# One tanh a step over both output halves, in one PSUM bank, in a recurrence behind a state-space layer

## The diff under test

Both halves of a part's recurrence sums lie side by side in one PSUM bank (columns 0 to 127 and 128 to 255), and h is laid out with the halves next to each other within a step. One ScalarE instruction of 128x32 takes the tanh of both. TensorE signals it once, after the last matmul of the step; the step's matmuls keep their order, and their two waits become one, ahead of the first. GpSimd's add and VectorE's prefill wait on the one semaphore. Of the 16 matmuls on zeros at the start, every other one no longer starts a bank.

```diff
--- before.py
+++ after.py
@@ -87,13 +87,14 @@
         state = sb("state", [P, BH, STEPS + 1])
         y = sb("y", [P, STEPS, BH])
         x1 = sb("x1", [P, 2, 2, HCOLS])
-        h = sb("h", [P, 2, STEPS, B])
+        h = sb("h", [P, STEPS, 2, B])
         out_sb = sb("out_sb", [P, OUT_RING, 2, HCOLS])
 
         BANK = 512
         psum = ctx.enter_context(nc.psum_tensor("psum", [P, 8 * BANK], FP32))
         banks = [psum[:, q * BANK:(q + 1) * BANK] for q in range(8)]
-        rec_ps = [banks[0:2], banks[2:4]]
+        rec_ps = [[bank[:, m * HCOLS:(m + 1) * HCOLS] for m in range(2)] for bank in (banks[0], banks[2])]
+        rec_both = [banks[0][:, 0:2 * HCOLS], banks[2][:, 0:2 * HCOLS]]
         conv_ps = [bank[:, 0:COLS].rearrange("p (j n) -> p j n", j=2) for bank in banks[4:6]]
         z_ps, x1_ps = banks[6:8]
 
@@ -130,8 +131,8 @@
         output_ready = sem("output_ready")
         x1_ready = sem("x1_ready")
         prefilled = [sem(f"prefilled{p}") for p in range(2)]
-        mm_ready = [sem(f"mm_ready{m}") for m in range(2)]
-        h_ready = [sem(f"h_ready{m}") for m in range(2)]
+        mm_ready = sem("mm_ready")
+        h_ready = sem("h_ready")
         out_ready = sem("out_ready")
 
         block = ctx.enter_context(nc.Block())
@@ -218,11 +219,11 @@
                 r, part = i % OUT_RING, i % 2
                 if i >= OUT_RING:
                     pool.wait_ge(stored[r], 16 * (i // OUT_RING))
+                pool.wait_ge(h_ready, 2 + 8 * (i + 1))
                 for m in range(2):
-                    pool.wait_ge(h_ready[m], 1 + 8 * (i + 1))
                     ins = pool.tensor_tensor(out_sb[:, r, m, :].rearrange("p (j t b) -> p j t b", j=2, t=8),
                                              x1[:, part, m, :].rearrange("p (j t b) -> p j t b", j=2, t=8),
-                                             h[:, m, part * 8:part * 8 + 8, :].rearrange("p t (j b) -> p j t b", j=2), ALU.add)
+                                             h[:, part * 8:part * 8 + 8, m, :].rearrange("p t (j b) -> p j t b", j=2), ALU.add)
                 ins.then_inc(out_ready, 1)
 
             def carry(n):
@@ -288,8 +289,8 @@
             logs = params[:, V_LOGS:V_LOGS + 2]
             nc.scalar.activation(logs_abs[:, :], logs, ACT.Abs).then_inc(logs_act, 1)
             for k in range(2):
-                nc.scalar.activation(h[:, k, STEPS - 1, :], params[:, V_TAPS + k * TAPS:V_TAPS + (k + 1) * TAPS],
-                                     ACT.Copy).then_inc(h_ready[k], 1)
+                nc.scalar.activation(h[:, STEPS - 1, k, :], params[:, V_TAPS + k * TAPS:V_TAPS + (k + 1) * TAPS],
+                                     ACT.Copy).then_inc(h_ready, 1)
             act.wait_ge(logs_act, 1)
             nc.scalar.activation(logs_exp[:, :], logs_abs[:, :], ACT.Exp, scale=-1.0).then_inc(logs_act, 1)
             act.wait_ge(logs_act, 2)
@@ -313,18 +314,18 @@
             square(1, 0)
             square(1, 1)
 
-            def step(n, s, m):
-
-                act.wait_ge(mm_ready[m], STEPS * n + s + 1)
-                if s % 8 == 0 and m == 0 and n >= 1:
+            def step(n, s):
+
+                act.wait_ge(mm_ready, STEPS * n + s + 1)
+                if s % 8 == 0 and n >= 1:
                     act.wait_ge(out_ready, 2 * n - 1 + s // 8)
-                src = rec_ps[s // 8][m][:, 0:HCOLS].rearrange("p (j t b) -> p j t b", j=2, t=8)[:, :, s % 8, :]
-                nc.scalar.activation(h[:, m, s, :].rearrange("p (j b) -> p j b", j=2), src, ACT.Tanh).then_inc(h_ready[m], 1)
+                src = rec_both[s // 8].rearrange("p (g t b) -> p g t b", g=4, t=8)[:, :, s % 8, :]
+                nc.scalar.activation(h[:, s, :, :].rearrange("p m (j b) -> p (m j) b", j=2), src, ACT.Tanh
+                                     ).then_inc(h_ready, 1)
 
             for n in range(BLOCKS):
                 for s in range(STEPS):
-                    step(n, s, 0)
-                    step(n, s, 1)
+                    step(n, s)
                     if n + 1 < BLOCKS:
                         if s == 0:
                             square(n + 1, 2)
@@ -422,18 +423,18 @@
             def step(s, m, k):
 
                 to = rec_ps[s // 8][m][:, 0:HCOLS].rearrange("p (j t b) -> p j t b", j=2, t=8)[:, :, s % 8, :]
-                before = h[:, k, (s - 1) % STEPS, :].rearrange("p (j b) -> p j b", j=2)
+                before = h[:, (s - 1) % STEPS, k, :].rearrange("p (j b) -> p j b", j=2)
                 for q in range(TILES):
                     at = m * P + q * Q
                     last = nc.tensor.matmul(to[q * Q:(q + 1) * Q], Wh_sb[:, k, at:at + Q], before,
                                             start=False, stop=k == 1, skip_group_check=True)
-                if k == 1:
-                    last.then_inc(mm_ready[m], 1)
+                if k == 1 and m == 1:
+                    last.then_inc(mm_ready, 1)
 
             pe.wait_ge(cleared, 1)
             for i in range(16):
                 last = nc.tensor.matmul(rec_ps[i // 2 % 2][i % 2][:, 0:HCOLS], zeros[:, :], zeros[:, :],
-                                        start=True, stop=True, skip_group_check=True)
+                                        start=i % 2 == 0, stop=True, skip_group_check=True)
             last.then_inc(warmed, 1)
             pe.wait_ge(Wps_in, 16)
             pe.wait_ge(params_in, 16)
@@ -483,9 +484,8 @@
 
             with pe.Fori(0, BLOCKS) as n:
                 for s in range(STEPS):
-                    pe.wait_ge(h_ready[0], n * STEPS + (s + 1))
+                    pe.wait_ge(h_ready, n * STEPS + (s + 2))
                     step(s, 0, 0)
-                    pe.wait_ge(h_ready[1], n * STEPS + (s + 1))
                     step(s, 0, 1)
                     step(s, 1, 0)
                     step(s, 1, 1)
@@ -570,7 +570,7 @@
                     dve.wait_ge(b_ready, 2)
                 for m in range(2):
                     if n:
-                        dve.wait_ge(h_ready[m], STEPS * n + 1)
+                        dve.wait_ge(h_ready, STEPS * n + 2)
                     nc.vector.tensor_copy(rec_ps[1][m][:, 0:HCOLS], b_cols[:, m, :]).then_inc(prefilled[1], 1)
 
             def evacuate(n):
```

## The program it belongs to

```python
x = x + L0(x)                       # convolution, projections, scan, output projection
xW = einsum('ntd,dh->nth', x, Wx) + b
def step(h_prev, xw_t):
    h_next = tanh(h_prev @ Wh + xw_t)
    return h_next, h_next
hs = scan(step, cond_1024, xW)      # 256 steps, batch 16, width 256
out = x + hs
```

## Where the time went without the edit

| | before |
|---|---|
| median of 3 runs (lowest to highest) | 237.44 us (237.43 to 238.98) |
| the profiled execution: its time, and its span | 239.49 us, 237.7 us |
| PE (matmul) busy | 218.5 us, 92% |
| PEld (weight load) busy | 196.5 us, 83% |
| DVE (VectorE) busy | 151.4 us, 64% |
| ACT (ScalarE) busy | 131.8 us, 55% |
| POOL (GpSimd) busy | 39.8 us, 17% |
| chain that ended last | PE 92%, issue 6% |

### One profiled run, no edit

How to read it: one execution, slowest core, us unless ns; L and a number is a source line. 1 busy time by engine, 2 the same in 40 slices (tenths; PEclk the granted TensorE clock), 3 DMA queues, 4 the chain that set the end, 5 groups by cost and what they waited for, 6 DMA issues and landing times.

```text
span 237.7 us, 27401 instructions
## 1 busy us (share of the span) xinstructions
PE 218.5 (92%) x12608; PEld 196.5 (83%) x12608; DVE 151.4 (64%) x461; ACT 131.8 (55%) x684; POOL 39.8 (17%) x93
## 2 busy tenths in 40 slices
PE   8949676479999999999999999999999999999994
PEld 8849665469898989888888889898989898989893
DVE  4215075419697979787888888797979696543100
ACT  4013043246675757575757575757585848485442
POOL 2000002001121212121212222222222222211111
PEclk9967889958999999999999999999999999999999
DMA  6999105414737383737373838383836202000000
GB/s 173 309 292 347 55 6 137 158 50 122 231 103 250 95 249 100 244 103 243 93 257 83 267 88 259 89 267 84 270 84 225 69 22 66 22 22 23 22 22 22
DMA packets 25815, 33.41 MB, mean 141 GB/s; under 512 B 1728, under 2 KB 20416, under 8 KB 25792
## 3 DMA queue, kind: packets, MB, share of 16 engines
q1 hardware_dynamic: 25056, 32.25, 45.7%
q10 hardware_dynamic: 736, 0.89, 1.4%
HBM read 28.94 MB, written 4.19 MB: 139 GB/s over the span
## 4 chain that ended last, share of the span: by engine, by line
PE 92%; issue 6%; DVE 0%; POOL 0%; POOLq 0%; ACT 0%
PE psum L428 37%; PE psum L358 18%; PE psum L419 14%; PE psum L388 9%; PE psum L410 8%; PE psum L396 4%; PE psum L435 3%; POOL out_sb L223 0%; DVE conv L581 0%; POOLq L48 0%; PE psum L444 0%; DVE x L663 0%; ACT h L322 0%; DVE zeros L545 0%; POOLq L222 0%
## 5 line engine op out<-in xcount | busy, mean ns | idle before, releaser
L428 PEld LDWEIGHTS psum<-h,Wh_sb 128*32 128x32 f32 x8192 | 116.2, 111 | 24.7 <-ACT h L322 16.1
L428 PE MATMUL psum<-h,Wh_sb 128*32 128x16 f32 x8192 | 127.3, 186 | 7.0 <-issue 6.7
L322 ACT ACTIVATE h<-psum 128x16 f32<-128x16 f32 x512 | 87.9, 183 | 79.9 <-PE psum L428 71.3
L686 DVE SCALAR_TENSOR_TENSOR conv_acc<-x_sb,params,conv_acc 128x256 f32<-128x256 f32 x160 | 73.4, 492 | 0.0
L419 PE MATMUL psum<-x,Wx_sb 128*32 128x128 f32 x1056 | 55.5, 281 | 0.5 <-DVE x L663 0.5
L223 POOL TENSOR_TENSOR out_sb<-x,h 128x128 f32<-128x128 f32 x64 | 32.9, 534 | 111.8 <-ACT h L322 111.8
L358 PE MATMUL psum<-slots,diag 128*32 128x128 f32 x1024 | 48.4, 277 | 0.9 <-issue 0.9
L388 PE MATMUL psum<-conv,Wps_sb 128*32 128x128 f32 x576 | 24.6, 278 | 6.6 <-issue 5.5
L611 DVE SCALAR_TENSOR_TENSOR z_log<-z_sq,z_exp 128x128 f32<-128x128 f32 x16 | 4.7, 291 | 39.6 <-ACT z_sq L274 39.6
L663 DVE SCALAR_TENSOR_TENSOR x<-psum,params,x_sb 128x128 f32<-128x128 f32 x64 | 19.3, 342 | 13.9 <-PE psum L410 13.9
L419 PEld LDWEIGHTS psum<-x,Wx_sb 128*32 128x32 f32 x1056 | 27.0, 112 | 1.3 <-issue 0.8
(11 more groups left out here) (48 smaller groups left out, 114.3 us busy)
## 6 DMA issues: line engine op xcount, KB each, us to landing
slots<-in_x SPq DMA_DIRECT2D x26, 640.0 KB, 4.0
x_sb<-in_xb SPq DMA_DIRECT2D x16, 256.0 KB, 4.5
out_dram<-out_sb SPq DMA_DIRECT2D x32, 128.0 KB, 1.7
x_now<-in_xb SPq DMA_DIRECT2D x14, 256.0 KB, 2.6
early<-in_x_first SPq DMA_DIRECT2D x6, 512.0 KB, 8.1
Wx_sb<-in_Wx ACTq DMA_DIRECT2D x1, 256.0 KB, 6.8
Wh_sb<-in_Wh ACTq DMA_DIRECT2D x1, 256.0 KB, 7.1
Wps_sb<-in_Wps ACTq DMA_DIRECT2D x1, 192.0 KB, 4.8
```

Source lines behind the costliest of these rows:

```text
L322: nc.scalar.activation(h[:, m, s, :].rearrange("p (j b) -> p j b", j=2), src, ACT.Tanh).then_inc(h_ready[m], 1)
L428: last = nc.tensor.matmul(to[q * Q:(q + 1) * Q], Wh_sb[:, k, at:at + Q], before, start=False, stop=k == 1, skip_group_check=True)
L686: ins = nc.vector.scalar_tensor_tensor(out=(conv if last else conv_acc)[:, k, :, :], in0=x_sb[:, k, :, first:first + JCOLS], scalar=params ...
```

## Expected

The recurrence was taken to bound the kernel: a chained step of 0.79 us against 0.72, +0.07 us on some 200 steps, +14 us, less some 2 us for ScalarE's filler, gave 249 us, range 241 to 258.

## Timing with the edit

The kernel now needs 3.6% more time.

| | before | changed |
|---|---|---|
| median | 237.61 us (4 runs, 237.43 to 238.98) | 246.34 us (4 runs, 245.55 to 247.36) |
| ratio to before | | 1.0357, 95% interval 1.0301 to 1.0413: slower |
| span of the profiled execution | 237.7 us | 244.9 us |
| PEld (weight load) busy | 196.5 us, 83% | 178.8 us, 73% |
| ACT (ScalarE) busy | 131.8 us, 55% | 94.5 us, 39% |

ScalarE has 37 us less to do, and the kernel takes 8.7 us more. The recurrence takes 10.5 us more; in the profiled execution of the changed kernel it also happened to begin 3.5 us earlier. From 15 to 32 us its granted clock was 0.90, against 0.73 before, and in the experiments' profiles the recurrence began anywhere from 30.0 to 33.2 us, with 0.70 to 0.83 in that stretch; I count nothing of that start to the change. From 60 to 230 us the granted clock was 1.00 in both.

A forecast was written before the change was run, and what follows sets the result against it.

The forecast's parts named there:

- the merged waits set the pace: In the recurrence: tanh waits for all 32 instructions, next step for all of h; slower by over 1% given 0.85.
- the rise of a chained step: Steps whose weight loads wait for h: period 0.79 us against 0.72, +0.07 us on some 200 steps, or +14 us.
- The sum for a chained step: Issue 0.24 to 0.31 us, last issue to tanh 0.26 to 0.29, tanh 0.21, wake-up 0.05: 0.76 to 0.86, likeliest 0.79.
- the steps paced by filler: Recurrence steps behind long filler, paced by TensorE, such as 0.85 us from 180.19 to 181.04, were to stay unchanged.
- took off 2 us: On ScalarE: filler no longer delays tanh, so some 2 us come off the +14 us.
- The case for a faster kernel: Pair's serial end sets today's pace; one tanh brings h 0.03 us earlier on 200 steps, about 231 us; faster: 0.07.
- a serial pair on ScalarE: A step's two tanh on ScalarE were taken as a serial pair, from which the change removes one of 183 ns.

## Looking back

### Why the prediction was right, and where it was off

The cause of the slowdown is the order of the waits, which the single tanh brings with it. Before, a step's first tanh started 0.16 us before the second, without waiting for the second half of the step's matmuls, and the next step's first matmuls started 0.10 us before the second tanh was done. Giving up both, with two tanh kept, lengthened a chained step (one whose start waits for the tanh of the step before) from 0.72 to 0.83 us (258.75 us in one run); making one tanh of the two took it back to 0.77 us and 246.34 us. So 0.11 us were lost and 0.06 us won per chained step. Either loss alone was enough: with both tanh merely held until the step's last matmul the kernel took 249.12 us (one run), and with the step merely held until both tanh were done, by one semaphore, 248.96 us. The shared bank had no part: with two banks and one tanh over both it took 247.52 us.

- The forecast was that the merged waits set the pace and make the kernel slower. Both were right: 246.34 us lies in the range of 241 to 258 us, 2.7 us below the 249 us forecast. That the total came so near is in part luck, as the points below show: the rise of a chained step was put too high and counted for too many steps, and the steps around the filler, put at no change, took longer together.
- The sum for a chained step (issue of the loads, last issue to the tanh, the tanh, waking TensorE) gave 0.79 us and it is 0.77: the loads issue in 0.24 us (0.24 to 0.31 was the estimate), the tanh takes 197 ns (0.21 us), the last issue to the tanh 0.28 us (0.26 to 0.29) and the wake-up 0.05 us. The rise of 0.07 us on some 200 steps, 14 us, was too large: it is about 0.05 us on nine steps of a block (0.45 us in all), 144 steps and 7.2 us.
- The step that missed is that the steps paced by filler (pieces of other work between two steps of the recurrence) would keep their length. Step 8 of a block, ahead of the output projection, fell from 0.86 to 0.78 us: before, the wait in the middle of a step also held up the filler that stands behind it in TensorE's queue (its first load came 0.44 us after the step's, now 0.31; with nothing but the single wait in the kernel before, step 8 took 0.79 us). Step 10, between the projections, rose from 0.73 to 0.87 us: its loads stood among filler, and with the tanh waiting for all of them the tanh came 0.62 us after the start (186.51 to 187.13) instead of 0.49 (169.94 to 170.43). The six steps around the filler (8 to 10 and 0 to 2) together took 0.13 us more in the mean of eleven blocks, about 2 us in 16. The block as a whole grew by 0.58 us, 9.3 us in 16 blocks, and not by the forecast 14 us.
- The forecast took off 2 us, since ScalarE's filler would no longer delay the tanh. They were hardly there: before, steps 12 to 14, with pieces of the first layer behind their tanh, were 0.72 to 0.73 us apart, like steps 4 to 7 (0.71 to 0.72), which mostly have none.
- The case for a faster kernel, that the end of the pair of tanh set the pace before, held a true part: the second half of h did reach TensorE late, and the step's loads took 0.33 us instead of 0.24 to wait for it. But curing that is worth less than what the merged waits cost.
- The forecast spoke of a serial pair on ScalarE. That the second tanh started 0.16 us behind the first (0.34 us for the pair, less 0.183) came from its wait and not from ScalarE: TensorE's signal for the second half came 0.16 us behind the first half's. With both tanh behind one wait they start 0.08 us apart.

The Trainium skill, "ScalarE: Activation LUTs", section "What ACT_TABLE_LOAD costs", says that an activation grows by 0.833 ns an element and that back-to-back activations overlap by about 93 ns. By the first, 16 columns more would be an estimated 13 ns, and the trace has 14 (183 to 197 ns). The second agrees for two tanh behind one wait (two times 181 ns in 0.26 us: about 100 ns of overlap). The pair in the kernel before, 0.34 us, does not test it, since its second tanh was waiting for TensorE.

### What to carry to other kernels

In a recurrence over two engines, count the distance between step starts along the chain, not the busy time: ScalarE had 37 us less work and the kernel lost 8.7 us. Before merging two halves into one instruction, write down what each half's signal released early; the merged form must win more than both overlaps together (here it won 0.06 us a step and lost 0.11). A wait in the middle of an engine's queue also holds up the independent work behind it, so that merging waits can shorten the steps paced by such work while it lengthens the chained ones.

### What the runs showed of the hardware

- With only the wait for all of h put into the kernel before, and its two tanh kept, a matmul that waits for two semaphores, both counted by ScalarE, started 0.12 us after the last tanh; with one semaphore counted by both it was 0.05 us, and the kernel took 248.96 instead of 268.17 us (19.2 us over 256 steps is 0.075 us a step). The trace with two semaphores has one semaphore instruction of 51 ns a step, 256 in all, at the line of the second wait. The Trainium skill, "Perfetto Trace Analysis", section "Identifying Dependency Chains", says that an instruction waiting on multiple engines may get separate semaphore instructions in front of it. The trace shows such an instruction here too, for two semaphores that one engine counts.
- One tanh of 128x32 over two PSUM banks took the same 197 ns as over one.
